# VectorE collects the products of the transforms one group of taps later

### What is the reference?

```python
# layer 1: sample at 9 offsets per pixel, convolve, normalise
for k in range(9):
    s = _bilinear(x, py[..., k], px[..., k])
    out = out + jnp.einsum('nchw,oc->nohw', s, wk[:, :, k])
...
x = jax.nn.relu(out + x)
# layer 2: filter in frequency
xf = jnp.fft.rfft2(x.astype(jnp.float32), axes=(2, 3), norm='ortho')
...
xc = (sr + 1j * si).reshape(B, C, H, Wf) * xf
out = jnp.fft.irfft2(xc, s=(H, W), axes=(2, 3), norm='ortho').astype(x.dtype)
return out + bias
```

### Which lines change?

The first product of a slot is collected after the third group of taps instead of the second. The second product is collected after the first group of the slot that follows; if it is the last one of its transform, it stays in its slot, after the third group and the first product. TensorE, ScalarE and GpSimd keep their order, and every wait keeps its place in front of its operation.

```diff
+        def held_back(name, g):
+
+            return g % 2 == 1 and g + 1 < len(groups_of_four(dict(STAGES)[name]))
+
...
                     if tiles:
                         lerp(p, q, j, t, 0)
+                    for name, g in folds(t - 2) if fold else ():
+                        if held_back(name, g):
+                            collect(f, o, name, g)
                     if table and t == PREP_SLOT:
                         read_offsets(p + 1)
...
                     if tiles:
                         lerp(p, q, j, t, 1)
-                    for name, g in behind[0:1]:
-                        collect(f, o, name, g)
                     if tiles:
                         lerp(p, q, j, t, 2)
-                    for name, g in behind[1:2]:
-                        collect(f, o, name, g)
+                    for name, g in behind:
+                        if not held_back(name, g):
+                            collect(f, o, name, g)
```

### What does the profiler show before the change?

One profiled execution on the slowest core, in us unless ns is written; L12 is line 12 of the kernel. 1 busy time (PEld: TensorE's weight loads), 2 busy tenths in 40 slices (PEclk: granted clock), 3 DMA queues, 4 the chain that ended last, 5 costly groups with the idle time before them and its releaser, 6 DMA issues. The chain is left out here.

```text
span 11097.7 us, 180462 instructions
## 1 busy us (share of the span) xinstructions
PE 8537.1 (77%) x45952; PEld 5091.0 (46%) x45952; DVE 7510.8 (68%) x17383; ACT 4399.5 (40%) x9710; POOL 4822.8 (43%) x6770
## 2 busy tenths in 40 slices
PE   8888888888888889885566776667667777766774
PEld 4544445555544445552344444444444444444331
DVE  7666667677666667673677766676776766675564
ACT  5545545555555455552222222222222322222345
POOL 2222222222221222223777767777777777774000
PEclk9999999999999999996788888788778877777886
DMA  0000000000000000005777777777777777774205
GB/s 16 13 13 13 13 13 13 13 1 13 13 13 13 13 13 13 7 1 157 234 218 221 222 220 212 221 225 225 218 219 221 224 218 214 225 216 124 93 0 185
DMA packets 374845, 1253.85 MB, mean 113 GB/s; under 512 B 70424, under 2 KB 71960, under 8 KB 359448
## 3 DMA queue, kind: packets, MB, share of 16 engines
q0 software_dynamic: 285696, 950.77, 29.4%
q1 hardware_dynamic: 85640, 265.63, 6.3%
q10 hardware_dynamic: 2448, 25.69, 0.6%
HBM read 1055.68 MB, written 186.12 MB: 112 GB/s over the span
## 5 line engine op out<-in xcount | busy, mean ns | idle before, releaser
L268 POOL DMA_INDIRECT sa_got<-scratch_table,sa_idx x3600 | 3620.0, 1006 | 1491.6 <-issue 1037.8
L902 POOL COPY at_kvsel<-at_kv 128x128 f32 x3136 | 1174.8, 375 | 3759.6 <-issue 3366.0
L335 DVE SCALAR_TENSOR_TENSOR sa_got<-sa_got,sa_frac 128x256 f32<-128x256 f32 (+1 forms) x3600 | 1525.1, 478 | 430.9 <-DMA sa_got<-scratch_table,sa_idx 362.1
L503 PE MATMUL sa_p_turn<-sa_ident,sa_smp 128*128 128x128 f32 (+1 forms) x3600 | 762.9, 335 | 1316.2 <-DVE sa_smp L340 1295.5
L646 ACT ACTIVATE sa_samp<-sa_p_turn 128x384 f32<-128x384 f32 (+1 forms) x1200 | 572.9, 485 | 1763.4 <-PE sa_p_turn L503 1761.8
L503 PEld LDWEIGHTS sa_p_turn<-sa_ident,sa_smp 128*128 128x128 f32 (+1 forms) x3600 | 493.3, 171 | 1600.3 <-issue 1597.7
L1210 DVE SCALAR_TENSOR_TENSOR at_oimg<-at_vpad,at_taps,at_oimg (+1 forms) x1584 | 1092.9, 690 | 114.2 <-DVE at_oimg L1198 67.6
L340 DVE SCALAR_TENSOR_TENSOR sa_smp<-sa_got,sa_frac 128x128 f32<-128x128 f32 (+1 forms) x3600 | 1054.6, 348 | 42.6
L1000 PE MATMUL at_bank<-at_vpad,at_diag 128*128 (+1 forms) x2016 | 887.7, 556 | 0.0
L510 PE MATMUL sa_p_conv<-sa_samp,sa_wdcn 128*128 128x512 f32 (+1 forms) x2016 | 862.2, 585 | 17.8 <-ACT sa_samp L646 17.8
L1353 ACT ACTIVATE at_probT<-at_bank 128x512 f32<-128x512 f32 x784 | 468.3, 597 | 980.7 <-PE at_bank L978 975.0
(11 more groups left out here) (226 smaller groups left out, 14255.9 us busy)
## 6 DMA issues: line engine op xcount, KB each, us to landing
scratch_table<-sa_trow SPq DMA_DIRECT2D x416, 256.0 KB, 5.1
sa_got<-scratch_table,sa_idx POOLq DMA_INDIRECT x3600
at_flat<-in_x SPq DMA_DIRECT2D x16, 1568.0 KB, 10.1
scratch_after<-at_oimg SPq DMA_DIRECT2D x16, 1568.0 KB, 6.9
sa_shared<-scratch_after SPq DMA_DIRECT2D x16, 1568.0 KB, 9.1
sa_xin<-scratch_after SPq DMA_DIRECT2D x64, 392.0 KB, 5.5
scratch_after<-sa_img ACTq DMA_DIRECT2D x16, 1568.0 KB, 7.8
qu_xin<-scratch_after SPq DMA_DIRECT2D x16, 1568.0 KB, 6.6
```

Source lines behind the costliest of these rows:

```text
L268: pool.indirect_dma_start(out=got[rows, slot, k, :], out_offset=None, in_=tables[j][:, :], in_offset=bass.IndirectOffsetOnAxis(ap=idx[rows ...
L335: last = dve.scalar_tensor_tensor(out=got[rows, slot, k, 0:2 * C], in0=got[rows, slot, k, 2 * C:4 * C], scalar=frac[rows, j, 3 * g + k, t, ...
L503: last = pe.transpose(p_turn[(j + t + g) % 2][:, k * TP:k * TP + m], smp[0:m, g, k, :], ident[0:m, 0:m])
L902: copy = pool.tensor_copy(kvsel[:, buf(odd, v), :, k, :], kv[:, bass.ds(src, 1), :, :].rearrange("c o t p -> c (o t) p"))
```

### How fast was the old version?

| | us |
|---|---|
| time before, median of 3 runs | 11089.42 (11079.5 to 11097.09) |
| the profiled execution | 11099.33 |
| its span | 11097.7 |
| PE busy | 8537.1 (77%) |
| DVE busy | 7510.8 (68%) |
| POOL busy | 4822.8 (43%) |
| ACT busy | 4399.5 (40%) |

### What was expected?

GpSimd's gathers were taken to bound the sampling phase. Savings of 3 x 14 = 42 us, perhaps a little more, gave 11089 - 45 = 11044 us, between 11005 and 11085.

### Faster or slower?

Change in run time: -1.8%.

The kernel after takes 10891.15 us (median of 4 runs, 10885.84 to 10895.32) beside 11090.99 us for the kernel before (one more run of it than the three above). The ratio is 0.9821, with a 95% interval of 0.9804 to 0.9838, so about 200 us are gone. The prediction was a gain of 45 us.

A forecast was written before the change was run, and what follows sets the result against it.

The forecast's parts named there:

- That the pace is GpSimd's: Sampling phase: GpSimd's gathers set the pace, 225 of them filling some 294 us of a period of about 311 us.
- That about 17 us of a period are waits for VectorE, and only these can be saved: Sampling phase: the remaining 17 us or so of a period are waits for VectorE's interpolation, the only time that can be saved.
- That only the waits of slots 8 and 9 pay: Other product waits become waits for gathers or other work and give nothing, since GpSimd isn't held there.
- That slots 8 and 9 save 3 us a period: Slots 8 and 9: 1.7 + 1.3 = 3 us earlier for a long-waiting gather, 42 us over 14 periods.
- The way to the slower side: Transform ends: both last collects follow the third group, delaying next stage and convolution; 25 us more, 11114 us; slower 0.06.

### Why the gain was more than four times the forecast

**The main cause.** GpSimd's gathers set the pace, and the change lets VectorE keep up with them: GpSimd's idle time ahead of gathers fell from 1491.6 to 1299.8 us, by 192 of the 200 us that the kernel gained (11090.99 to 10891.15 us, ratio 0.9821, 0.9804 to 0.9838). Before, a slot's first collect stood ahead of its third group of taps. VectorE waited there for a product; TensorE, once it had made the slot's products, waited some 1.7 us for the third group before it did the rest of the slot, and the next slot's first product stood behind that rest. In slots 5 to 7 of the fourth period this loop set steps of 10.94 us from one slot's first collect to the next slot's, though VectorE's own work was about 8.6 us (10.93 less a wait of 2.37). GpSimd takes about 11.8 us for a slot's nine gathers (9 x (1.006 + 0.30)). So after the convolution had stalled VectorE in slot 4, VectorE won back 0.8 us a slot on GpSimd. Without the loop the steps are 9.06 and 8.98 us, so it wins back 2.7, and by slot 7 it waits for gathers again. With the first collect moved behind the third group, and nothing else changed, the kernel took 10932.17 us beside 11086.18, a gain of 154 us.

**That the pace is GpSimd's: right.** With four different placements of the collects the time moved by 85, 102, 154 and 0 us where GpSimd's idle time moved by 88, 96, 156 and 6. The Trainium skill, "Perfetto Trace Analysis", section "What 'DMA-bound' means", names such a case: the track of the issuing engine is solid with slices of descriptor generation. The trace comes near it, with issues of about 1006 ns and gaps of 0.30 us between them.

**That about 17 us of a period are waits for VectorE, and only these can be saved: too small, but not what failed.** From first gather to first gather a period took 316.2 us (mean of 14), where the prediction had 311, and GpSimd's waits of more than 0.5 us made up 22.8 us of it. Of the 411.9 us of waits for VectorE in the trace of the kernel before, much of which the prediction took for ordinary gaps of 0.3 us, 295 us lay in 92 waits of more than 0.5 us. The kernel after still has 7.9 us of such waits in a period of 302.2 us. So a period became 14 us shorter, which would have found room in 17 us as well.

**That only the waits of slots 8 and 9 pay: wrong, and the largest error.** The prediction said that the other waits for products "give nothing, since GpSimd isn't held there". With only the collects of slots 4 to 7 moved, and those of slots 8 to 11 where they were, the kernel took 11001.61 us beside 11086.18, a gain of 85 us. GpSimd isn't held at that moment because some of its six buffers are still free; but VectorE, late and with no gather to wait for, carries what it lost on to the next stall, and GpSimd pays in slots 10 to 12 (186.9 us of long waits over 14 periods before, 71.6 in that run, 10.3 in the kernel after). The sign was there: in slots 5 to 11 of the kernel before VectorE has no wait for a gather in any of the 14 periods.

**That slots 8 and 9 save 3 us a period: too small.** The 3 us were TensorE's wait of 1.7 us ahead of the matmuls that turn the offsets, and a product wait of 1.3 us in slot 9. With only the collects of slots 8 to 11 moved the kernel took 10983.98 us beside 11086.18, a gain of 102 us or 7.3 us in each of 14 periods. Both terms held: TensorE's wait went, and the product waits of slot 9 fell by 1.4 us a period (19.2 us to none in 14). Two were missing: the matmuls that turn the offsets became 2.6 us shorter (their 14 stretches sum to 98.6 us, before 135.3), at a granted clock of 0.62 to 0.97 where it had been 0.50 to 0.73, and the product waits of slots 10 and 11 went as well (16.1 us in 14, 1.15 each). Together that is 6.8 us a period; the terms are read from the traces, and none had a run of its own. With the whole change the offsets' stretches sum to 109.1 us.

**The way to the slower side: not seen.** The prediction's case for a slower kernel was that two collects at a transform's end delay the next stage and the convolution behind it. VectorE's waits for the convolution's result in slot 12, right behind such an end, did not grow; they fell from 126.8 to 108.3 us over 14 periods. Whether such a delay exists and other gains hide it was not tried.

**Which half does it.** With the first collect moved behind the third group and nothing held for the next slot, the kernel took 10932.17 us (ratio 0.9855, 0.9838 to 0.9872). With the first collect in its old place and only the second held, it took 11095.8 us (1.0004, 0.9993 to 1.0014). The halves don't add: holding the second product is worth about 40 us, but only once the loop is cut. GpSimd's long waits fall with it in slots 10 to 12 (22.4 to 10.3 us) and in slot 15 (81.8 to 65.9); why in the latter was not tried.

The Trainium skill, "TensorE: Matmul & The Clock Gate", section "Architectural detail: the array is 16× 32×32, not 1× 128×128", says that VectorE's queue is strictly first in, first out. The trace agrees: in slot 8 of the kernel before a group of taps stood behind a collect for 11.40 us and ran only after it.

### What carries over to other kernels?

When one engine sets the pace and may run some buffers ahead, don't look only at the moments in which it waits: a wait of a later engine with no wait for the pace-setter's data after it is carried on, and paid at the next stall. Sum such waits from one stall to the next, and compare the step of each engine per slot. In an engine that works in order, an operation that waits for a slower partner belongs behind the work that the partner itself waits for.

### What was not expected of the hardware?

TensorE's granted clock in the matmuls that turn the offsets. The windows view of the kernel before, in slot 8 of the fourth period: the stretch with the two products and the three groups, then the offsets (stretch, length, PE busy (instructions), granted clock, DMA share, GB/s).

```profile
6173.65:6178.13 4.48, 2.77 (x26) 1.00 0.73 200
6178.13:6188.58 10.45, 10.45 (x52) 0.50 0.73 210
```

The same two stretches of the kernel after:

```profile
6135.94:6138.69 2.75, 2.75 (x27) 1.00 0.73 213
6138.69:6144.43 5.74, 5.74 (x52) 0.96 0.76 209
```

The same matmuls took 10.45 us at the lower level of 1.2 GHz and 5.74 us at nearly the upper one of 2.4 GHz. Ahead of the slow stretch TensorE had been idle for 1.71 of 4.48 us, and ahead of the fast one it had not been idle. These two are near the ends of a spread. In the timelines some 1.7 us of idle stand ahead of the offsets in each of 14 periods wherever slot 8 collects its first product before the third group: the sums of the 14 stretches are 135.3 us in the kernel before, 131.8 with only the collects of slots 4 to 7 moved and 136.6 with only the second product held back. Where the first collect of slot 8 comes after the third group no idle stands there, and the sums are 109.1 us with the whole change, 98.6 with only slots 8 to 11 moved and 109.6 with nothing held back. So the clock is higher there without that idle. But it falls without it too: 12 of the 14 stretches of the kernel after took 7.50 to 8.81 us, with no idle ahead of them. What else lowers it stays open. The Trainium skill, "Perfetto Trace Analysis", section "Matmul Optimizations", says that TensorE scales its power with its utilization, so that matmuls should follow back to back; the six sums agree, and the 12 stretches show that this alone did not keep the clock up.
